# Audio tower on one core: VectorE's small chains in the mixer laid between large operations, values ahead of queries

## The edit

VectorE's helpers that made it wait for itself behind each small operation are taken out. Each link of a chain is a function of its own with a semaphore of its own, and the step calls the links with other operations between them; the drains of the statistics become semaphores too. The first three operations of the inverse root alternate with the row numbers of the routing, the other eight stay together at the end of the step. The selection of the second half moves from step 1 to step 2. On TensorE the value product comes directly after the retention, the scores go one pair of heads after another (0, 1, 3, then 2 behind the gate), the router moves to the step after. On ScalarE the value copies come before the queries, the keys after them.

```diff
             def step(s):
-                if here(s - 1):
-                    values_out(s - 1)
                 if s == 1:
                     evacuate_x(range(CHUNKS - 2, CHUNKS))
                 if here(s):
                     normalise(s, s)
+                if here(s - 3):
+                    xhat(s - 3, s)
+                if here(s):
                     ln_out(s)
-                if here(s - 3) and not here(s):
-                    xhat(s - 3, s)
                 if here(s - 2):
                     tanh(s - 2)
+                if here(s - 1):
+                    squares(s - 1)
                 if here(s - 4):
                     weigh(s - 4)
-                if here(s - 3) and here(s):
-                    xhat(s - 3, s)
-                if here(s - 1):
-                    squares(s - 1)
+                if here(s):
+                    values_out(s)
+                    queries_out(s)
+                    keys_out(s)
+                    gate_out(s)
                 if here(s - 3):
                     xn_out(s - 3)
-                if here(s):
-                    keys_out(s)
-                    queries_out(s)
-                    gate_out(s)
...
+            def root(s, k):
                 v, w, a, b = var_all[:, :], root_all[:, s % 2, :], root_a[:, :], root_b[:, :]
-                dve.drain()
-                nc.vector.tensor_scalar(b, v, -0.5, None, ALU.mult)
-                root_step(nc.vector.tensor_scalar(a.bitcast(I32), v.bitcast(I32), 1, None, ALU.logical_shift_right))
-                root_step(nc.vector.tensor_scalar(w.bitcast(I32), a.bitcast(I32), -1.0, float(0x5F3759DF), ALU.mult, ALU.add))
...
+                if k:
+                    dve.wait_ge(s_root, ROOT_OPS * (s + 1) + k)
+                if k == 0:
+                    done = nc.vector.tensor_scalar(a.bitcast(I32), v.bitcast(I32), 1, None, ALU.logical_shift_right)
...
+                done.then_inc(s_root, 1)
...
-            def place(g):
+            def rank_out(g):
                 dve.wait_ge(s_rank, g + 1)
                 nc.vector.tensor_tensor(rank[:, :, :], seen, cst[:, C_REGION:C_REGION + E].unsqueeze(1).to_broadcast([P, GT, E]),
                                         ALU.add).then_inc(s_rankread, 1)
...
+            def rank_of_choice(g):
...
+            def row_numbers(g):
                 if g >= ROWBUF:
                     dve.wait_ge(s_scat[g % ROWBUF], g // ROWBUF * 2 * GT * 16)
+                dve.wait_ge(s_posf, g + 1)
+                nc.vector.tensor_copy(pos[:, g % ROWBUF, :], posf[:, :, :].rearrange("p k t -> p (k t)")).then_inc(s_pos, 1)
...
+                if 0 <= s < G + 3:
+                    roots_done(s - 1)
                 if here(s):
                     minus_mean1(s, s)
-                if here(s - 3):
-                    minus_mean2(s - 3, s)
-                if here(s - 2):
-                    norm_heads(s - 2, s)
-                if here(s - 4):
-                    choose(s - 4)
+                if here(normal):
+                    minus_mean2(normal, s)
+                if here(mid):
+                    norm_heads(mid, s)
+                if here(normal):
+                    factor(normal)
                 if s == 0:
-                    scores(range(NCH + 2, NCH + 5))
-                if here(s - 1):
-                    probs(s - 1)
+                    scores(range(NCH + 3, NCH + 5))
                 if s == 1:
-                    scores(range(NCH + 5, CHUNKS))
-                if here(s - 2):
-                    before_gate(s - 2)
-                if here(s - 4):
-                    place(s - 4)
-                if here(s - 2):
-                    gated(s - 2)
-                if here(s + 1):
-                    spread1(s + 1)
-                if here(s - 3):
-                    copy_row(s - 3)
-                if here(s - 1):
-                    head_variances(s - 1)
+                    scores(range(NCH + 5, CHUNKS - 1))
+                if s == 2:
+                    select(1)
+                if here(first):
+                    probs(first)
+                if here(route):
+                    best_logits(route)
+                if here(mid):
+                    before_gate(mid)
+                if s == 2:
+                    index_out(1)
+                if here(route):
+                    best_experts(route)
+                if here(new):
+                    spread1(new, range(0, 2))
+                if here(route):
+                    expert_numbers(route)
+                if here(new):
+                    spread1(new, range(2, GT))
+                if here(route):
+                    expert_masks(route)
+                if here(mid):
+                    gated(mid)
+                if here(route):
+                    chosen_experts(route)
+                if here(normal):
+                    copy_row(normal)
+                if here(route):
+                    chosen_count(route)
+                if here(new):
+                    mean1(new)
                 if s == 1:
-                    select(1)
-                if here(s - 2):
-                    residual(s - 2)
+                    scores(range(CHUNKS - 1, CHUNKS))
+                if here(first):
+                    head_sums(first)
+                if here(new):
+                    variance1(new)
+                if here(mid):
+                    residual(mid)
+                if here(first):
+                    head_variances(first)
+                if here(mid):
+                    spread2(mid)
+                if here(route):
+                    destinations(route)
+                    confidences(route)
+                if here(mid):
+                    mean2(mid)
+                if here(route):
+                    rank_out(route)
+                    counted(route)
+                if here(mid):
+                    variances2(mid)
                 if s == 2:
                     nc.vector.tensor_copy(w1_s[:, :, HID:HID + HC], b1_cols[:, :].rearrange("p (e c) -> p e c", c=HC))
                 if s < G + 2:
-                    inverse_roots(s)
-                if s == 1:
-                    index_out(1)
+                    dve.wait_ge(s_state, states(s))
+                    root(s, 0)
+                    root_half(s)
+                if here(route):
+                    rank_of_choice(route)
+                if s < G + 2:
+                    root(s, 1)
+                if here(route):
+                    row_of_choice(route)
+                if s < G + 2:
+                    root(s, 2)
+                if here(route):
+                    row_numbers(route)
+                if s < G + 2:
+                    for k in range(3, ROOT_OPS):
+                        root(s, k)
 
             scores(range(NCH))
             select(0)
             index_out(0)
...
             def scores(g):
+                pe.wait_ge(s_vc, g + 1)
+                pe.wait_ge(s_qc, g + 1)
                 pe.wait_ge(s_kc, g + 1)
-                pe.wait_ge(s_qc, g + 1)
-                pe.wait_ge(s_gc, g + 1)
-                pe.wait_ge(s_vc, g + 1)
-                for t in range(GT):
-                    for b in range(4):
-                        rows = slice(T * b, T * b + T)
-                        tokens = slice(t * P + T * b, t * P + T * b + T)
-                        for j in range(4):
-                            heads = slice(32 * j, 32 * j + 32)
+
+                def head_pair(j):
+                    heads = slice(32 * j, 32 * j + 32)
+                    for t in range(GT):
+                        for b in range(4):
+                            rows = slice(T * b, T * b + T)
+                            tokens = slice(t * P + T * b, t * P + T * b + T)
                             last = pe.matmul(pair_scores[rows, j, t, :], kT[heads, tokens], qeo[heads, t, :, rows],
                                              start=True, stop=True)
-                last.then_inc(s_sc, 1)
+                    return last
+
+                head_pair(0)
+                head_pair(1)
+                head_pair(3)
+                pe.wait_ge(s_gc, g + 1)
+                head_pair(2).then_inc(s_sc, 1)
...
             def value_rows(g):
+                pe.wait_ge(s_lnT, g + 1)
+                if g >= 1:
+                    pe.wait_ge(s_prob, g)
                 for j in range(GT):
...
             def step(s):
                 if here(s - 1):
                     scores(s - 1)
+                if s == 2:
+                    index_turn(1)
+                if here(s - 4):
+                    router(s - 4)
                 if here(s - 2):
                     turn_normed(s - 2)
                 if here(s):
                     turn_ln(s)
+                if here(s - 1):
+                    retention(s - 1)
+                if here(s):
+                    value_rows(s)
+                if here(s - 2):
+                    outward(s - 2)
+                if here(s - 3):
```

(144 more changed lines are left out.)

2 lines of the change are left out of this document (removed).

## What the kernel has to compute

```python
h = take(x, top16_of_each_block(x @ W + b))              # 4096 tokens of 128
l = layernorm(h)
q, k, v = (l @ W_Q), (l @ W_K), (l @ W_V)                # 8 heads of 16
ret = ((q @ k.T) / 4 * decay) @ v                        # within each row's 32 tokens
h = h + silu(l @ W_G + group_norm(ret) * gn_w + gn_b) @ W_O
u = layernorm(h); xn = layernorm(u) * ln_g + ln_b
top_p, top_i = top_k(softmax(xn @ Wg), 2); conf = top_p / top_p.sum()
o = gelu(xn @ W1[e] + b1[e]) @ W2[e] + b2[e]             # for the two chosen experts e
out = h + layernorm(u + sum(conf * o)) * out_g + out_b
```

## The kernel as it stood

| what | value |
|---|---|
| median of 3 runs (lowest to highest) | 409.82 us (409.4 to 412.23) |
| the profiled execution's own time | 410.68 us |
| its span in the trace | 408.8 us |
| TensorE matmul busy | 297.0 us (73%) |
| VectorE busy | 288.8 us (71%) |
| ScalarE busy | 214.7 us (53%) |
| GpSimd busy | 183.8 us (45%) |

### Profiler output for the unedited kernel

One profiled execution on the slowest core, in us unless ns is written; L12 is line 12 of the kernel. 1 busy time (PEld: TensorE's weight loads), 2 busy tenths in 40 slices (PEclk: granted clock), 3 DMA queues, 4 the chain that ended last, 5 costly groups with the idle time before them and its releaser, 6 DMA issues.

```text
span 408.8 us, 11566 instructions
## 1 busy us (share of the span) xinstructions
PE 297.0 (73%) x3353; PEld 260.0 (64%) x3353; DVE 288.8 (71%) x1493; ACT 214.7 (53%) x573; POOL 183.8 (45%) x189
## 2 busy tenths in 40 slices
PE   1896877286777695745300899999999999983920
PEld 0896846165666474544200899999999999981400
DVE  2888595977899888997672266666666676660895
ACT  1221155437766666631200677777877777750442
POOL 3003730057144644666674055555555555551441
PEclk9999998768898879885555699999999999995985
DMA  6999810044246301111131222222222222206723
GB/s 220 426 387 420 342 33 4 1 135 113 69 130 144 113 28 33 52 42 39 48 100 46 53 71 66 73 65 72 70 65 71 71 69 73 55 23 201 236 77 103
DMA packets 35829, 45.38 MB, mean 111 GB/s; under 512 B 6029, under 2 KB 29745, under 8 KB 33856
## 3 DMA queue, kind: packets, MB, share of 16 engines
q1 hardware_dynamic: 30432, 34.11, 25.4%
q0 software_dynamic: 5344, 10.60, 8.2%
HBM read 33.50 MB, written 11.65 MB: 110 GB/s over the span
## 4 chain that ended last, share of the span: by engine, by line
PE 42%; DVE 18%; issue 6%; ACT 5%; POOL 5%; DMA 2%; DVEq 1%; SPq 0%; POOLq 0%; ACTq 0%
PE bank L1106 17%; PE pscore L1115 15%; POOL routed L386 4%; PE bank L1098 2%; PE pscore L1137 2%; DVE stats L644 2%; PE pscore L957 2%; PE bank L1003 2%; ACT vblk L429 2%; DVE actT L748 1%; ACT xnT L557 1%; DVE root_a L666 1%; DVE root_a L667 1%; DVE root_all L668 1%; ACT qeo L483 1%
## 5 line engine op out<-in xcount | busy, mean ns | idle before, releaser
L400 POOL DMA_INDIRECT pairs<-yslot,dest x71 | 73.4, 1034 | 75.3 <-DVE dest L873 72.5
L536 ACT ACTIVATE hid<-bank,w_now 128x128 f32<-128x128 f32 x284 | 81.2, 369 | 30.1 <-PE bank L1106 30.1
L386 POOL DMA_INDIRECT routed<-xrow,pos x64 | 64.7, 1011 | 51.6 <-DVE pos L735 34.3
L1106 PE MATMUL bank<-xT,w_now 128*128 128x128 f32 x568 | 78.6, 282 | 0.5 <-ACT xT L528 0.5
L1115 PE MATMUL pscore<-arena,hid 128*128 x568 | 76.0, 277 | 0.4 <-ACT hid L536 0.4
L1106 PEld LDWEIGHTS bank<-xT,w_now 128*128 128x128 f32 x568 | 70.8, 196 | 2.1 <-ACT xT L528 0.8
L1115 PEld LDWEIGHTS pscore<-arena,hid 128*128 128x128 f32 x568 | 70.0, 194 | 0.6 <-issue 0.6
L375 POOL DMA_INDIRECT hsel<-x,index x32 | 30.8, 963 | 69.2 <-DVE index L639 60.0
L857 DVE COPY w_now<-arena 128x516 f32 x71 | 30.6, 431 | 31.3 <-issue 25.5
L608 DVE CUSTOM_DVE_ANT_0 arena<-arena,tokw 128x128 f32<-128x128 f32 x192 | 41.4, 288 | 8.6 <-DMA tokw<-L_tok_W 4.5
L528 ACT ACTIVATE xT<-bank,lnb,lng 128x128 f32<-128x128 f32 x71 | 33.2, 467 | 23.6 <-PE bank L1098 23.6
(11 more groups left out here) (157 smaller groups left out, 528.5 us busy)
## 6 DMA issues: line engine op xcount, KB each, us to landing
arena<-x SPq DMA_DIRECT2D x15, 1024.0 KB, 12.8
xin<-routed SPq DMA_DIRECT2D x71, 65.5 KB, 1.8
arena<-L_ffn_W SPq DMA_DIRECT2D x16, 256.0 KB, 4.0
arena<-pairs SPq DMA_DIRECT2D x8, 512.0 KB, 8.3
out<-gateT SPq DMA_DIRECT2D x8, 256.0 KB, 2.3
pairs<-yslot,dest POOLq DMA_INDIRECT x71
routed<-xrow,pos POOLq DMA_INDIRECT x64, 2.5
arena<-x SPq DMA_DIRECT2D x1, 768.0 KB, 5.3
```

Of the source, the lines that this page charges most:

```text
L386: nc.gpsimd.indirect_dma_start(out=routed, out_offset=bass.IndirectOffsetOnAxis(ap=pos[:, g % ROWBUF, n:n + 1], axis=0), in_=xrow[:, g % R ...
L400: nc.gpsimd.indirect_dma_start(out=pairs, out_offset=bass.IndirectOffsetOnAxis(ap=dest[:, u:u + 1], axis=0), in_=yslot[:, u, :], in_offset ...
L536: nc.scalar.activation(hid[:, u % 2, c, :], bank[2 + u % 2][:, c * P:(c + 1) * P], ACT.Gelu_apprx_tanh, bias=w1_now[:, u % 2, HID + c:HID ...
L1106: last = pe.matmul(bank[2 + n % 2][:, c * P:(c + 1) * P], w1_now[:, n % 2, c * P:(c + 1) * P], xT[:, n % 2, :], start=True, stop=True)
```

## On the chip

Run time went down by 4.0%.

| | before | after |
|---|---|---|
| median (lowest to highest) | 410.52 us (409.4 to 412.23) | 394.71 us (393.39 to 396.49) |
| span of the profiled execution | 408.8 us | 392.9 us |

The ratio after to before is 0.9601, 95% interval 0.9564 to 0.9638: 15.8 us faster. VectorE's busy time fell from 288.8 to 278.0 us, TensorE's rose from 297.0 to 301.3 us. The mixer's order of steps tells where the time went. A step begins, for this account, with VectorE's head normalisation; the last piece of the mixer is GpSimd's last scatter. Steps 4 to 7 are full; in step 8 no new group enters.

What follows compares the result with a forecast made beforehand. VectorE, much of its time waiting for itself, was taken to set the pace of the mixer's full steps. The terms 12 - 4 - 3.5 gave 4.5 us gained, 405.3 us predicted, range 397.5 to 412 us.

Steps and rivals of the forecast that it cites:

- the links: VectorE's mixer steps: some 20 small dependent operations get other work between them, about 0.1 us each, 12 us gained over six steps.
- the tail: GpSimd's last steps: row numbers written late make 24 scatters queue where 16 did; 4 us charged.
- The loop: Scores, mask, gate, outward product: not expected to undo the gain by itself; as the limit, the strongest opposing case, 413 us.
- The scores: TensorE's scores by head pair: 128 starts need 3.0 us, not 1.8 us; 3.5 us lost over about half the steps.

## Afterwards

### Why the prediction was wrong

The measured time, 394.71 us, lies below the whole range that was given, 397.5 to 412 us; 4.5 us of gain were forecast and 15.8 us came. The direction was right, and two of the three terms, the links and the tail, came near in size. Two steps failed: the sum held nothing for the mixer's start, which gave 9.4 us, and it charged 3.5 us for the new order of the scores, which cost nothing that the runs can tell.

The main cause of the outcome: VectorE sets the pace of the mixer's steps, and its own length of a step fell, without its waits, from 14.0 to 11.7 us, 1.9 us of it because the latency of its links (small operations, each read by a later one) is now covered by other operations. With the covering alone taken away (the wait put right behind each link, all orders the same) the kernel took 404.62 us, and VectorE's own length was 13.6 us a step.

The gain needs a second thing: values first, that is, the value product and its copies ahead of the queries, keep the loop through TensorE and ScalarE short enough that VectorE hardly waits. With values put back behind the gate and the covering kept the kernel took 423.76 us, slower than the kernel before, with VectorE waiting 29.5 us in five steps in place of 2.5 us. That kernel also had the router's copy ahead of the value copies and a lower granted clock of TensorE, 0.70 against 0.88, so how much of this loss is the place of the values alone was not tried. With values first alone, in the old order of VectorE, the time was 0.991 of the kernel before; with all of the change but the covering 0.981; with all of it 0.960. So the gain isn't a sum of two independent parts, and the covering, laid on last, is the largest piece.

Point by point:

- The links. The forecast took 20 links at 0.1 us, 2.0 us a step. That was right: the wait put back behind each link costs 1.94 us a step. That 12 us, for six full steps, came near is partly luck: there are four full steps, each shorter by 2.4 to 2.5 us, and a fifth shorter by 0.9 us, together 10.7 us, of which the covered links are 9.7 us. The Trainium skill, in "VectorE: DVE Perf Modes", section "The DRAIN you can't avoid", reports eight copies that took 13.88 us with a semaphore behind each and 13.88 us with one behind the last, and says that "the semaphore costs nothing extra here". By these figures such a copy takes 1.7 us (13.88 over eight, an estimate). For the operations of 8 to 64 elements in this kernel the trace differs, 0.24 us from start to start with a wait in between and 0.11 to 0.14 us with another operation in between, and the measurement decides.
- The loop. The forecast said that values ahead of queries shorten the path from outward product to scores, and only that this loop would not undo the gain. It was more than a safeguard. The mask now starts 0.67 us into VectorE's step in place of 2.59 us, as the choice of experts no longer lies ahead of it, so less of VectorE's work covers a late score; that this is why the loss was so large was not tried by itself. With values put back TensorE stood still for 3.19 us before the scores until the copies were done, and the step took 17.86 us on average in place of 12.23 us.
- The scores. 3.5 us were charged because the retention products, which alternate only output strips of 32 columns, start more slowly than the scores, which alternated row strips before the change. This step failed. The retention's weights fill all 128 rows, those of the scores 32, so the comparison was between unlike loads; that the rows are the reason was not tried. By head pair the 128 scores start within 1.9 us, before within 1.8 us, and with the old order put back the kernel took 395.4 us against 394.71 us. The Trainium skill, in "TensorE: Matmul & The Clock Gate", section "Measured speedup vs the span model", lists three tiles packed by columns (M=32, N=512) as "within ~5ns of row-tiling". The trace agrees for the scores' tiles of 32 rows and 32 columns, 15 against 14 ns from start to start (1.9 and 1.8 us over 127); the retention products, with 128 rows, start 24 ns apart (1.5 us over 63).
- The tail. 4 us were charged because late row numbers would make 24 scatters queue for GpSimd where 16 did. They did, and 3.7 us were measured from step 9 to the last scatter. With the row numbers of the last steps put early again that distance went from 40.7 back to 37.4 us, and the kernel took 392.74 us.
- The start. This term was missing, and it is the larger part of the miss: step 4 begins 9.4 us earlier, for which the sum held nothing. VectorE's waits from 41 us up to step 4 fell from 12.1 to 6.3 us. Before, 4.3 us of them were for the first gather and 5.4 us for the scores; after, 1.6 and 0.9 us. With the start's scoring chunks and the selection put back alone step 4 began 2.1 us later; values first alone, in the old order, brought it forward by 3.7 us; the covered links made 0.3 us. What is left, about 3.3 us if these add up, which was not tried, stays open; the rest of VectorE's new order is the likely place. The trace of the kernel before showed these waits, and the forecast counted full steps only.

The sum with measured terms is -9.4 - 10.7 + 3.7 + 0.5 = -15.9 us, the difference of the two spans; the 0.5 us are behind the last scatter.

### What to carry to other kernels

Price a chain of small operations by the distance of its starts, with and without something between them, and count what else there is to put between; here 0.1 us for each link was a good price. Then look at the loop that runs through the other engines and is nearly as long: a shorter engine only gains what that loop leaves, and moving an operation towards the head of a step takes away what used to cover its wait. Count the filling and emptying steps of a software pipeline too: here they moved by 9.4 us and by 3.7 us, against 10.7 us in the five steps between.

### What the runs showed of the hardware beyond that

One step of about 12 us was longer in several kernels while VectorE's busy time in it stayed near 11.9 us. The windows of the changed kernel, one line for each of steps 4 to 7 (the window, its length, the busy time and count of TensorE, weight loads, VectorE, ScalarE and GpSimd, then TensorE's granted clock, DMA share and GB/s):

```profile
101.37:113.25 11.88, 10.79 (x240) 7.98 (x239) 11.57 (x71) 10.20 (x22) 1.49 (x2) 1.00 0.31 97
113.25:125.24 11.99, 11.76 (x239) 9.10 (x239) 11.65 (x71) 10.29 (x22) 8.54 (x9) 0.86 0.62 196
125.24:138.87 13.63, 11.99 (x244) 9.51 (x241) 11.88 (x71) 10.41 (x22) 8.36 (x9) 0.87 0.13 42
138.87:150.42 11.55, 10.66 (x240) 7.89 (x240) 10.82 (x62) 10.17 (x21) 7.84 (x9) 1.00 0.16 50
```

At a granted clock of 1.00, its level of 2.4 GHz, a step of the changed kernel takes 11.55 to 11.88 us; the one of 13.63 us has 0.87, part of it at the lower level of 1.2 GHz. But a low clock doesn't always make a long step (11.99 us at 0.86). The timeline of TensorE, VectorE's wait in this step and two finer windows show what came first:

```profile
125.25 0.39 PE L1160 MATMUL bank<-wgate,xnT 128*128 128x8 f32 x2
127.03 0.83 PE L1160 MATMUL bank<-wgate,xnT 128*128 128x8 f32 x6 [1.40 <-issue]
```

```profile
DVE topg L690 <- PE bank L1160: 0.8, 1, 0.8
```

```profile
125.63:127.03 1.40, 0.00 (x1) 0.00 (x0) 1.40 (x3) 1.40 (x5) 1.03 (x2) 1.00 0.14 48
127.90:131.10 3.20, 3.20 (x68) 2.87 (x71) 2.68 (x21) 1.62 (x4) 2.29 (x3) 0.50 0.16 47
```

At the full clock TensorE stood still for 1.40 us between the second and the third of the router's eight matmuls, waiting for nothing that the profile shows, and VectorE then waited 0.8 us for the router. The clock was granted at 0.50 only afterwards, from about 127.9 to 131.1 us. So in this step the standstill leads, and the wait for the router is where it reaches VectorE. Such a standstill within one group of matmuls also stands at the longest step of the kernel before (1.50 us, a step of 16.05 us), of the kernel with the old order of the scores (1.95 us, 16.13 us) and of the one with the old start (1.87 us, 15.52 us); with values first alone none is seen in steps 4 to 8, and they took 14.04 to 14.90 us. The order of the two is not always the same: in the kernel before the clock had fallen by 141 us, ahead of the standstill at 141.37 us. What TensorE waited for in these standstills stays open.
